# Layer 0 combine: ScalarE writes the transposed rows into layer 1's layout, and TensorE reads them there with a stride

## What was changed

`wT` and its semaphore `d_wnT` are gone. ScalarE writes the quad's transposed rows straight into `wnT`, where neighbouring b lie 64 elements (256 bytes) apart, and the projection of q reads them from there in the same order. GpSimd's copy is gone.

```diff
-        wT = sb("d_wT", [P, 2, QUAD, P])
...
+        def of_quad(m):
+
+            return wnT[:, :, m * QUAD:(m + 1) * QUAD].rearrange("d b i -> d i b")
...
-                if 0 <= n - 2 < COUNT:
-                    m = n - 2
-                    pool.wait_ge(s["d_wT"], done(m))
-                    nc.gpsimd.tensor_copy(wnT[:, :, m * QUAD:(m + 1) * QUAD],
-                                          wT[:, m % 2].rearrange("d i b -> d b i")).then_inc(s["d_wnT"], 1)
...
-                    nc.tensor.matmul(pQ[:], wq[:], wT[:, m % 2].rearrange("d i b -> d (i b)"),
+                    nc.tensor.matmul(pQ.rearrange("d (i b) -> d i b", i=QUAD), wq[:], of_quad(m),
                                      start=True, stop=True).then_inc(s["d_pQ"], 1)
...
-                    reuse(act, s["d_wnT"], m, 2)
-                    nc.scalar.activation(wT[:, m % 2].rearrange("d i b -> d (i b)"), pT[:], ACT.Identity, bias=beta[:, 0:1],
+                    nc.scalar.activation(of_quad(m), pT.rearrange("d (i b) -> d i b", i=QUAD), ACT.Identity, bias=beta[:, 0:1],
                                          scale=gamma[:, 0:1]).then_inc(s["d_wT"], 1)
```

More of the change, by code:

```diff
@@ L1216, in layer0_combine @@
         s = sems("d_const d_rk d_rks d_window d_acc d_acck d_st d_mv d_ve d_ve2 d_rstd d_gain d_shift "
-                 "d_wn d_pT d_wT d_wnT d_h d_pQ d_q d_pB d_pos0 d_pos1",
+                 "d_wn d_pT d_wT d_h d_pQ d_q d_pB d_pos0 d_pos1",
                  dma="d_load d_got0 d_got1 d_got2 d_got3 d_out0 d_out1")
```

## The computation

```python
h = h + _L0_ffn_ref(_layernorm(h, axis=-1), ...)          # out of the experts: combined here
# _L1_attn_ref(_layernorm(h)), its first lines:
wn = _layer_norm(w, ln_gamma, ln_beta)                    # rows (i, b, d), i of 64, b of 128, d of 128
heads = jnp.einsum('ibd,ed->ibe', wn, Wqkv)               # q, k, v
...
BD = _rel_shift(jnp.einsum('ibnd,jnd->ijbn', q_h + r_r_bias, r_k))
```

## Where the time went without the edit

| | |
|---|---|
| median of 3 runs | 2059.01 us (2049.38 to 2064.05) |
| profiled execution: time | 2053.76 us |
| profiled execution: span | 2052.1 us |
| busy: TensorE matmul / weight load | 1704.3 us (83%) / 1487.0 us (72%) |
| busy: VectorE | 1117.6 us (54%) |
| busy: ScalarE | 875.4 us (43%) |
| busy: GpSimd | 790.7 us (39%) |
| between 1190 and 1210 us, inside the stage: TensorE, VectorE, ScalarE, GpSimd busy | 19.42, 19.48, 17.25, 11.09 of 20 us |

### One profiled run, no edit

The page is one execution under the profiler, slowest core; times in us unless marked ns, Lnnn a source line. Parts: engine busy times, 40 slices in busy tenths (PEclk is TensorE's granted clock), DMA queues, the critical chain, the costliest instruction groups (busy, mean ns, idle before and its releaser), DMA issues. The chain is left out here.

```text
span 2052.1 us, 47209 instructions
## 1 busy us (share of the span) xinstructions
PE 1704.3 (83%) x14383; PEld 1487.0 (72%) x14383; DVE 1117.6 (54%) x3547; ACT 875.4 (43%) x1800; POOL 790.7 (39%) x840
## 2 busy tenths in 40 slices
PE   5888419999999999999999597888866409999990
PEld 3555319999999999999999364555655408888880
DVE  2788816666656665666565693776577701222214
ACT  2655314444444444444444384555411104444440
POOL 6888741111111111111111352333278744554550
PEclk9989759999999999999999798998866559999995
DMA  5333231221222222222221474222111027666647
GB/s 131 111 104 101 67 91 47 54 59 47 54 55 50 58 52 49 61 49 49 61 49 34 130 277 150 84 85 83 29 41 39 16 67 217 182 173 164 167 124 252
DMA packets 227940, 190.61 MB, mean 93 GB/s; under 512 B 27428, under 2 KB 197447, under 8 KB 225779
## 3 DMA queue, kind: packets, MB, share of 16 engines
q1 hardware_dynamic: 198880, 147.16, 26.6%
q0 software_dynamic: 20224, 32.04, 5.1%
q10 hardware_dynamic: 8594, 8.40, 1.2%
HBM read 112.60 MB, written 85.24 MB: 96 GB/s over the span
## 5 line engine op out<-in xcount | busy, mean ns | idle before, releaser
L1048 POOL DMA_INDIRECT YT<-e_y_t,e_place x152 | 148.5, 977 | 698.2 <-DVE e_y_t L1175 681.5
L1065 PE MATMUL ps<-e_xT,e_w1s 128*128 128x128 f32 x2432 | 323.1, 276 | 0.4 <-ACT e_xT L1124 0.4
L1071 PE MATMUL ps<-e_xT,e_w3s 128*128 128x128 f32 x2432 | 322.2, 276 | 0.0
L1087 PE MATMUL ps<-w,e_g_t 128*128 x2432 | 321.3, 275 | 0.0
L1117 ACT ACTIVATE e_gate_t<-ps 128x512 f32<-128x512 f32 x304 | 181.5, 597 | 285.0 <-PE ps L1065 285.0
L1065 PEld LDWEIGHTS ps<-e_xT,e_w1s 128*128 128x128 f32 x2432 | 297.7, 193 | 0.6 <-ACT e_xT L1124 0.6
L1071 PEld LDWEIGHTS ps<-e_xT,e_w3s 128*128 128x128 f32 x2432 | 297.0, 193 | 0.0
L1087 PEld LDWEIGHTS ps<-w,e_g_t 128*128 128x128 f32 x2432 | 295.7, 192 | 0.2 <-issue 0.2
L1161 DVE TENSOR_TENSOR e_g_t<-e_gate_t,ps 128x512 f32<-128x512 f32 x304 | 209.2, 688 | 105.6 <-PE ps L1071 103.6
L2147 POOL DMA_INDIRECT YT<-i_y_t,i_place x160 | 155.4, 971 | 177.9 <-DVE i_y_t L2205 87.4
L1143 DVE COPY e_w3s<-w 128x512 f32 x304 | 130.1, 428 | 165.8 <-issue 165.1
(11 more groups left out here) (275 smaller groups left out, 2659.5 us busy)
## 6 DMA issues: line engine op xcount, KB each, us to landing
i_w<-in_L_ffn_W SPq DMA_DIRECT2D x64, 512.0 KB
f_bd<-BD SPq DMA_DIRECT2D x128, 128.0 KB, 2.7
BD<-d_pos SPq DMA_DIRECT2D x15, 1024.0 KB, 4.9
XS<-filler SPq DMA_DIRECT2D x38, 325.0 KB, 4.5
w<-in_L_ffn_W SPq DMA_DIRECT2D x48, 256.0 KB
e_x<-XS SPq DMA_DIRECT2D x152, 70.0 KB
YT<-filler SPq DMA_DIRECT2D x38, 256.0 KB, 4.4
i_x<-XS SPq DMA_DIRECT2D x64, 130.0 KB
```

The source lines that it names most:

```text
L1048: nc.gpsimd.indirect_dma_start(out=YT0, out_offset=bass.IndirectOffsetOnAxis(ap=place[:, n % RING:n % RING + 1], axis=0), in_=y[:, n % RIN ...
L1065: last = nc.tensor.matmul(p1[p][:, bass.ts(c, P)], w1s[:, p, bass.ts(c, P)], xT[:, m % 2, :], start=True, stop=True)
L1071: last = nc.tensor.matmul(p3[p][:, bass.ts(c, P)], w3s[:, p, bass.ts(c, P)], xT[:, m % 2, :], start=True, stop=True)
L1087: last = nc.tensor.matmul(py[p][:, 0:D], g[:, p, c, :], w2[:, bass.ds(e, 1), c, :].rearrange("p o d -> p (o d)"), start=(c == 0), stop=(c ...
```

## Forecast, written ahead of the run

ScalarE was taken to bound the combine's steady loop. 2059 us - 1 (copy gone) + 12 (strided read) = 2070 us, lowered to 2067 us in case moving data pay less; range 2052 to 2081 us.

## Measured

Slower: a run takes 0.87% more time than it did.

| | before | after |
|---|---|---|
| median | 2063.05 us (8 runs, 2049.38 to 2067.69) | 2075.7 us (8 runs, 2071.8 to 2087.22) |
| ratio after / before | | 1.0087, 95% interval 1.0057 to 1.0118 |
| profiled execution: time | 2053.76 us | 2083.66 us |
| combine stage, first sum to start of last ScalarE copy | 1149.34 to 1248.02: 98.68 us | 1148.66 to 1266.79: 118.13 us |

The kernel became slower: 0.87% of 2063 us is 18 us, and the interval runs from 12 to 24 us; the two medians lie 12.65 us apart, near its lower end. The combine stage alone is 19.45 us longer in the trace.

A forecast was written before the change was run, and what follows sets the result against it.

The forecast's parts named there:

- ScalarE's chain sets the end: Layer 0's combine: ScalarE sets the 5.38 us pass; dropping GpSimd's copy gives 0 to 2 us over the stage.
- The strided read costs 0.76 us a pass: Combine's projection on TensorE: 0.76 us longer, whole into ScalarE's 0.68 us wait; 15 to 16 passes cost about 12 us.
- the case in which moving data pay less: Combine's projection: moving data pay less for the stride than weight loads; allowing for it lowered 2070 to 2067 us.
- The strided write is nearly unchanged: ScalarE's write of transposed rows in the combine: taken as nearly unchanged from 0.78 us, with no like row.
- the risk: ScalarE's strided write in the combine might cost up to 0.4 us a pass (6 us).
- the case that the prediction held against itself: Combine: both strided accesses cost, 0.76 and 0.5 us a pass, 20 us, giving 2081 us; slower by over 1%: 0.20.

## Looking back

### Why the prediction was right on the chain and the read, and short on the write

**The main cause.** The kernel takes about 18 us more (ratio 1.0087) because two instructions in a row in the combine stage step 256 bytes in SBUF from every element to the next: ScalarE's write of the transposed rows went from 0.78 to 1.24 us, and the projection on TensorE, which waits for it and for which ScalarE waits in turn, from 1.12 to 1.96 us. That happens once for each quad, and the pass of the steady loop (one quad) grew from 5.38 to 6.68 us. The stage, from VectorE's first sum to the start of ScalarE's last copy, grew from 98.68 to 118.13 us. With the copy left out and neither access strided the stage took 98.57 us; with the read alone strided it took 13.1 us more than that, with the write alone 6.9 us more. With the same addresses visited in runs of four neighbouring elements, the projection and the write were back at 1.13 and 0.78 us and the stage at 98.14 us.

**ScalarE's chain sets the end, and removing GpSimd's copy gains 0 to 2 us.** Right. Without the copy VectorE's sum with H fell from 1.45 to 0.69 us, as said. But with the copy out and neither strided access in, the pass stayed at 5.38 us and the stage at 98.57 us against 98.68 us: VectorE's gain turned mostly into a wait, of 0.60 us for the score row.

**The strided read costs 0.76 us a pass, all of it in ScalarE's wait, about 12 us in all.** Right, and slightly low. The price came from weight loads in another stage (0.19 us more for 256 columns with the same stride), also at a granted clock of 1.00. Moving data paid 0.84 us for two passes of 512 columns, which is 0.82 ns a column against 0.74 ns in the weight loads. With the read alone strided, ScalarE's wait grew from 0.68 to 1.52 us, the stage by 13.1 us over the kernel with neither access, and the kernel by 12 us over the kernel before. The sum, 2070 us, was then lowered to 2067 us for the case in which moving data pay less; they paid more, so this step went the wrong way.

**The strided write is nearly unchanged.** This is the term that was mis-sized. It cost 0.46 us a quad and 6.9 us over the stage; the prediction left it out of its sum and named 0.4 us a pass (6 us) only as the risk. With that risk the sum would have been 2059 - 1 + 12 + 6 = 2076 us. What came is the case that the prediction held against itself, both accesses at 0.76 and 0.5 us a pass and 20 us in all: the stage grew by 19.45 us.

**The time.** The measured 2075.7 us lies inside the range of 2052 to 2081 us because the range had been drawn wide enough for that case; the sum itself was short by the write. Of the 8.7 us between it and the forecast of 2067 us, 4.0 us are the kernel before, which came out at 2063.05 us in 8 executions and not at 2059.01 us. That the change stayed within 1% doesn't speak for the smaller sum either: 12 us and 20 us both lie below 1% of 2059 us.

**A rule that bears on it.** The Trainium skill, "SBUF — State Buffer", section "Door 1: The DMA port swizzle", says that SBUF is organised in lines of 16 bytes, and that each access that moves to a new line costs extra, so that an f32 stride is free only within four elements. The runs agree: one element per line cost 0.84 us in the read and 0.46 us in the write, and with four neighbouring elements at a time both instructions took 1.13 and 0.78 us, as with a contiguous tile.

### What to carry to other kernels

Dropping a copy from an engine with time to spare (GpSimd was busy 11.09 of 20 us) by moving its rearrangement into the instructions that set the pass trades free time for time that counts; look at who waits for the copy before counting its duration as a gain. Where a layout must be changed on the way, let the innermost dimension be the one that is contiguous in SBUF, even if only four f32 long, and put the large step on the PSUM side. A price for a strided access can be read from the kernel itself, from any instruction elsewhere that already reads with that stride, at the same granted clock: here the strided and the contiguous weight loads took 0.51 and 0.32 us at a clock of 1.00, but 0.55 and 0.53 us at 0.50. Look for a like row of the engine that writes, too; where there is none, put a price on the write all the same.

### What the runs showed of the hardware

- The large step costs on the SBUF side only. With the quad's four tiles as the innermost dimension of both instructions, ScalarE read PSUM and TensorE wrote PSUM with 512 bytes from one element to the next, at 0.78 us and 1.13 us, the durations of the contiguous form. The Trainium skill, "PSUM — Partial Sum Buffer", section "Specifications (TRN2)", says that any non-contiguous pattern in PSUM slows matmuls significantly; here two f32 passes of 512 columns did not slow, and the measurement decides for this shape.
- A VectorE sum of two SBUF tiles and a GpSimd copy that reads SBUF hold each other up. The sum with H took 1.45 us beside the copy, 0.69 us in the first three quads, which had no copy yet, and in all 16 once the copy was gone. The copy took 1.06 us where it started just before this sum, and up to 1.62 us where it started together with the sum before it (also of two SBUF tiles, 0.69 us). The Trainium skill, "SBUF — State Buffer", section "Who interferes with whom", names this pair, a VectorE instruction with two SBUF inputs against a GpSimd instruction that reads SBUF; the trace agrees.
- Layer 1's attention, from its first to its last copy of a result into readT, took 184 us at a mean granted clock of 0.96 (the kernel without the copy and with neither access strided), 189 us at 0.94 (before) and 198 us at 0.89 (after, and also with the read alone strided). Whole executions go with the clock in the same way: the 31 of the kernel before span 19 us, with 0.901 to 0.905 in the 14 that took 2047 to 2054 us and 0.894 to 0.898 in the 17 that took 2057 to 2066 us. What sets the clock in a given execution was not tested.
